# Output projection and first feed-forward matrix as three products of halves, in a transformer kernel

## The diff under test

The output projection and the first feed-forward matrix become three F32R products each: high weights by high data, high by low, low by high. Their weights are loaded into the space of the raw q, k and v weights; ScalarE copies the high halves and GpSimd subtracts, once a layer. The results' high half is the copy that ScalarE made before, their low half is a new subtraction of VectorE, two for each tile, and one for each sequence for the layer norm's output. The squares of q and k share two buffers where they had four, the squares of the layer norm share a buffer with its deviation, and mask and pick are stored once and read with a stride of zero. The first layer's q, k and v weights are loaded and split while the retention runs. In the retention's start the square and deviation of the first sequence go ahead of the decay tables.

```diff
@@ transformer_stage: buffers
-        wo = sb("wo", [128, PAIRS, 128])
-        w1 = sb("w1", [128, 2 * HID])
+        wraw, whi, wlo, wraw_loaded, whi_ready, wlo_ready = first
+        woraw = wraw[:, 0:INNER].rearrange("p (a b) -> p a b", b=128)
+        wohi = sb("wohi", [128, PAIRS, 128], F32R)
+        wolo = sb("wolo", [128, PAIRS, 128], F32R)
+        w1raw = wraw[:, INNER:INNER + 2 * HID]
+        w1hi = sb("w1hi", [128, 2 * HID], F32R)
+        w1lo = sb("w1lo", [128, 2 * HID], F32R)
-        mask = sb("mask", [128, 2, CH], BF16)
-        pick = sb("pick", [32, 2, CH], F32R)
+        mask = sb("mask", [128, 2, 2 * WIN], BF16)
+        pick = sb("pick", [32, 2, PAIRS], F32R)
-        sqr = sb("sqr", [128, 4, CH])
+        sqr = sb("sqr", [128, 2, CH])
-        ot = sb("ot", [128, PAIRS, 2 * TILE])
+        othi = sb("othi", [128, PAIRS, 2 * TILE], F32R)
+        otlo = sb("otlo", [128, PAIRS, 2 * TILE], F32R)
+        xnhi = sb("xnhi", [128, L], F32R)
+        xnlo = sb("xnlo", [128, L], F32R)
@@ SyncE, once a layer
-                    if 0 < l < DEPTH and rest == 2:
+                    if 0 <= l < DEPTH and rest == 0:
                         load_wo(l)
+                        load_w1(l)
@@ GpSimd: high halves come from two copies of ScalarE, high_wo and high_w1
+                    if 0 <= l < DEPTH and rest == 2:
+                        low_wo(l)
+                    if 0 <= l < DEPTH and rest == 5:
+                        low_w1(l)
@@ TensorE, score and shift
-                        nc.tensor.matmul(PS[e], identb[:, :], mask[:, min(n % TPS, 1), :], start=True, stop=False,
+                        nc.tensor.matmul(PS[e], identb[:, :],
+                                         mask[:, min(n % TPS, 1), :].unsqueeze(1).broadcast_to([128, PAIRS, 2 * WIN]),
+                                         start=True, stop=False,
-                        last = nc.tensor.matmul(PS[e], mt[:, :], pick[:, e, :], start=False, stop=True,
+                        last = nc.tensor.matmul(PS[e], mt[:, :],
+                                                pick[:, e, :].unsqueeze(2).broadcast_to([32, PAIRS, 2 * WIN]), start=False, stop=True,
@@ TensorE, output(h) and hidden(j, i)
                     for a in range(PAIRS):
-                        last = nc.tensor.matmul(bank(("wo", h))[:, 0:2 * TILE], wo[:, a, :], ot[:, a, :],
-                                                start=(a == 0), stop=(a == PAIRS - 1))
+                        for k, (wt, o) in enumerate(((wohi, othi), (wohi, otlo), (wolo, othi))):
+                            last = nc.tensor.matmul(bank(("wo", h))[:, 0:2 * TILE], wt[:, a, :], o[:, a, :],
+                                                    start=(a == 0 and k == 0), stop=(a == PAIRS - 1 and k == 2))
...
-                        nc.tensor.matmul(bank((kind, j, i))[0:HW[i], :], w1[:, at:at + HW[i]], xc[:, :],
-                                         start=True, stop=True).then_inc(turn_done, 1)
+                        for k, (wt, x) in enumerate(((w1hi, xnhi), (w1hi, xnlo), (w1lo, xnhi))):
+                            last = nc.tensor.matmul(bank((kind, j, i))[0:HW[i], :], wt[:, at:at + HW[i]], x[:, :],
+                                                    start=(k == 0), stop=(k == 2))
+                        last.then_inc(turn_done, 1)
@@ VectorE (low_xn(j), after normalize, is the same for xnlo and signals xn_ready)
+                def low_result(n, f):
+                    dve.wait_ge(othi_ready, 2 * n + f + 1)
+                    o = (slice(None), slice(4 * f, 4 * f + 4), slice(n % 2 * TILE, (n % 2 + 1) * TILE))
+                    nc.vector.tensor_tensor(otlo[o], bank(("on", n, f)).rearrange("p (i t) -> p i t", t=TILE),
+                                            othi[o].bitcast(FP32), ALU.subtract).then_inc(ot_ready, 1)
...
                         rotate(t + 2, 0)
                         rotate(t + 2, 1)
+                    if is_tile(t - 2):
+                        low_result(t - 2, 0)
+                        low_result(t - 2, 1)
+                    if is_tile(t + 2):
                         sum_squares(t + 2, 0)
                         rotate(t + 2, 2)
                         rotate(t + 2, 3)
@@ ScalarE
                 def square(n, i):
                     act.wait_ge(qk_done, 4 * n + i + 1)
-                    if i % 2 == 0 and n:
-                        act.wait_ge(ss_done, 2 * n - 1 + i // 2)
-                    nc.scalar.activation(sqr[:, i, :], PK[i % 2], ACT.Square).then_inc(sq_done, 1)
+                    if i % 2 == 0 and (n or i):
+                        act.wait_ge(ss_done, 2 * n + i // 2)
+                    nc.scalar.activation(sqr[:, i % 2, :], PK[i % 2], ACT.Square).then_inc(sq_done, 1)
...
+                    nc.scalar.activation(xnhi[:, :], xc[:, :], ACT.Identity, bias=lnb[:, 0:1],
+                                         scale=lng[:, 0:1]).then_inc(xnhi_ready, 1)
...
+                    if job(t, 4) is not None:
+                        affine(job(t, 4))
                     if is_tile(t):
                         copy_weights(t, 0)
                         copy_weights(t, 1)
-                    if job(t, 4) is not None:
-                        affine(job(t, 4))
@@ retention_stage (ScalarE, then GpSimd two sequences later; SyncE loads wraw behind the inputs)
+                    if p == 3 and b in (2, 3, 4):
+                        i = (1, 0, 2)[b - 2]
+                        act.wait_ge(wraw_loaded, 16)
+                        nc.scalar.activation(whi[:, i * INNER:(i + 1) * INNER], wraw[:, i * INNER:(i + 1) * INNER],
+                                             ACT.Copy).then_inc(whi_ready[i], 1)
@@ retention_stage, the first steps of ScalarE
+                nc.scalar.preload_act_table_set("natural_log_exp_and_others")
+                square_x(0)
+                act.wait_ge(gam_ready, 1)
+                nc.scalar.activation(gam[:, :], gam[:, :], ACT.Exp).then_inc(exps_done, 1)
+                inverse_deviation(0)
```

More of the change, by code:

```diff
@@ L100, in _, with retention_stage @@
                                          bias=eps[:, 0:1]).then_inc(std_done, 1)
-def retention_stage(nc, ps, sem, w, xn, xr, kept, ones, eps, ident):
+def retention_stage(nc, ps, sem, w, xn, xr, kept, ones, eps, ident, first):
+    wraw, whi, wlo, wraw_loaded, whi_ready, wlo_ready = first
     with ExitStack() as c:
@@ L168, in retention_stage @@
         prep = sem("ret_prep")
[L169 to L173, removed]
+        gam_ready = sem("ret_gam_ready")
+        exps_done = sem("ret_exps_done")
         tables_ready = sem("ret_tables_ready")
@@ L279, in _ @@
                     load_x(b)
+                sp.dma_start(wraw[:, :], w["tr_wqkv"][0:128, :]).then_inc(wraw_loaded, 16)
                 for b in range(SEQS):
@@ L341, in _ @@
                         residual(b - 1)
+                    if p == 3 and b in (4, 5, 6):
+                        i = (1, 0, 2)[b - 4]
+                        cols = slice(i * INNER, (i + 1) * INNER)
+                        pool.wait_ge(whi_ready[i], 1)
+                        nc.gpsimd.tensor_tensor(wlo[:, cols], wraw[:, cols], whi[:, cols].bitcast(FP32),
+                                                ALU.subtract).then_inc(wlo_ready[i], 1)
             @block.tensor
@@ L568, in _ @@
                         sum_squares(b + 1)
-                    if p == 2 and is_seq(b + 2):
+                    if p == 2 and 0 < b + 2 < SEQS:
                         correction(b + 2)
@@ L647, in copy_out @@
                     nc.scalar.activation(po[:, :], bank("out", b, 0), ACT.Copy).then_inc(out_read, 1)
[L649 to L653, removed]
+                nc.scalar.preload_act_table_set("natural_log_exp_and_others")
[3 more added lines that the diff above has]
+                inverse_deviation(0)
+                act.wait_ge(gam_ready, 2)
+                nc.scalar.activation(lng[:, :], gam[:, :], ACT.Ln).then_inc(exps_done, 1)
+                act.wait_ge(exps_done, 2)
                 for h in range(HEADS):
@@ L669, in _ @@
                         square(b + 1)
-                    if p == 0 and is_seq(b + 2):
+                    if p == 0 and 0 < b + 2 < SEQS:
                         square_x(b + 2)
@@ L1057, in _, with transformer_stage @@
                             exponential(u, i)
-def transformer_stage(nc, ps, sem, w, xa, ones, eps, ident):
+def transformer_stage(nc, ps, sem, w, xa, ones, eps, ident, first):
     with ExitStack() as c:
@@ L1073, in transformer_stage @@
         FIRST_PERIOD, PERIODS = -5, NT + 6
-        whi = sb("whi", [128, 3 * INNER], F32R)
-        wlo = sb("wlo", [128, 3 * INNER], F32R)
-        wraw = sb("wraw", [128, 3 * INNER])
-        wo = sb("wo", [128, PAIRS, 128])
-        w1 = sb("w1", [128, 2 * HID])
+        wraw, whi, wlo, wraw_loaded, whi_ready, wlo_ready = first
+        woraw = wraw[:, 0:INNER].rearrange("p (a b) -> p a b", b=128)
[4 more added lines that the diff above has]
```

(100 more changed lines are left out.)

35 lines of the change are left out of this document (17 added, 18 removed).

## What the kernel has to compute

```python
qkv = x @ Wqkv                     # 128 -> 3 * 1024, 16 heads of 64
q = l2norm(q) * qs;  k = l2norm(k) * ksc      # then rotated by position
sim = jnp.where(mask, -inf, q @ k.T * 8)      # windows of 32: own window and the one before
out = softmax(sim) @ v             # -> (tokens, 1024)
x = out @ Wo + x                   # 1024 -> 128
a, gate = jnp.split(layernorm(x) @ W1 + b1, 2, -1)   # 128 -> 2 * 341
x = a * gelu(gate) @ W2 + b2 + x
```

## Baseline

| | us |
|---|---|
| time, median of 3 runs | 4518.24 (4501.77 to 4518.69) |
| the profiled execution: its time, its span | 4515.73, 4513.5 |
| TensorE busy (matmul) | 4049.5, 90% |
| VectorE busy | 2952.2, 65% |
| ScalarE busy | 2690.6, 60% |
| GpSimd busy | 2415.2, 54% |
| a VectorE operation of 128x512 from PSUM (L1687) | 0.681 |
| a weight load of 128x128 for the output projection (L1546) | 0.190 |

### Its profile

How to read it: one execution, slowest core, us unless ns; L and a number is a source line. 1 busy time by engine, 2 the same in 40 slices (tenths; PEclk the granted TensorE clock), 3 DMA queues, 4 the chain that set the end, 5 groups by cost and what they waited for, 6 DMA issues and landing times. The chain is left out here.

```text
span 4513.5 us, 159955 instructions
## 1 busy us (share of the span) xinstructions
PE 4049.5 (90%) x69386; PEld 2706.1 (60%) x69386; DVE 2952.2 (65%) x4406; ACT 2690.6 (60%) x4867; POOL 2415.2 (54%) x2162
## 2 busy tenths in 40 slices
PE   6789999999999999999999999999999995588887
PEld 4556676666666666766666666666666662122223
DVE  4566666767666666666666666666666764477755
ACT  5455666666666666666666656666656663266665
POOL 3375656656566666566665656666666650211105
PEclk9989999999999999999999999999999997599978
DMA  0123222332222322223222232222232221211100
GB/s 27 54 59 82 61 69 60 77 81 66 64 63 69 87 70 62 70 58 97 64 63 64 63 88 66 71 63 67 65 79 60 68 62 31 42 26 25 28 11 23
DMA packets 163965, 271.59 MB, mean 60 GB/s; under 512 B 40228, under 2 KB 49444, under 8 KB 162244
## 3 DMA queue, kind: packets, MB, share of 16 engines
q1 hardware_dynamic: 163272, 261.39, 23.2%
HBM read 23.96 MB, written 4.19 MB: 6 GB/s over the span
## 5 line engine op out<-in xcount | busy, mean ns | idle before, releaser
L1377 POOL TENSOR_TENSOR tr_qm<-tr_qm,tr_qn 128x1024 f32<-128x1024 f32 x384 | 907.1, 2373 | 324.6 <-DVE tr_qn L1654 324.3
L1767 ACT ACTIVATE tr_sqr<-ps 128x512 f32<-128x512 f32 x768 | 457.3, 596 | 653.6 <-PE ps L1434 620.3
L1371 POOL TENSOR_TENSOR tr_qm<-tr_qm,tr_rn 128x1024 f32<-128x1024 f32 x384 | 723.8, 1906 | 15.1
L1434 PE MATMUL ps<-tr_whi,tr_xhi 128*128 128x512 f32 x1152 | 561.0, 487 | 34.4 <-POOL tr_wlo L1392 23.1
L1651 DVE TENSOR_TENSOR tr_qm<-ps,tr_rope 128x512 f32<-128x512 f32 x768 | 526.6, 686 | 74.8 <-ACT tr_sqr L1767 55.3
L1654 DVE TENSOR_TENSOR tr_qn<-ps,tr_rope 128x512 f32<-128x512 f32 x768 | 521.9, 680 | 0.0
L1536 PE MATMUL ps<-ident,tr_qm 128*128 128x128 f32 x3072 | 431.5, 281 | 55.8 <-ACT tr_pt L1793 47.5
L1662 DVE TENSOR_REDUCE tr_ss<-tr_sqr 128x16 f32<-128x1024 f32 x384 | 463.5, 1207 | 0.0
L1671 DVE TENSOR_REDUCE tr_nmx<-ps 128x8 f32<-128x512 f32 x384 | 247.3, 686 | 328.3 <-PE ps L1476 328.3
L1793 ACT ACTIVATE tr_pt<-ps 128x512 f32<-128x512 f32 x384 | 209.1, 595 | 421.5 <-PE ps L1503 421.5
L1434 PE MATMUL ps<-tr_wlo,tr_xhi 128*128 128x512 f32 x1152 | 458.7, 398 | 0.9 <-issue 0.9
(11 more groups left out here) (235 smaller groups left out, 7352.3 us busy)
## 6 DMA issues: line engine op xcount, KB each, us to landing
tr_v<-tr_tv SPq DMA_DIRECT2D x1152, 128.0 KB
tr_v<-tr_tv SPq DMA_DIRECT2D x672, 64.0 KB
tr_wraw<-in_tr_wqkv SPq DMA_DIRECT2D x6, 1536.0 KB
tr_xs<-xa SPq DMA_DIRECT2D x48, 128.0 KB, 2.4
tr_xf<-xa SPq DMA_DIRECT2D x48, 128.0 KB, 2.3
tr_xs<-xa SPq DMA_DIRECT2D x48, 127.8 KB, 3.0
tr_xf<-xa SPq DMA_DIRECT2D x48, 127.8 KB, 2.3
sm_qs<-sm_hi SPq DMA_DIRECT2D x64, 64.0 KB
```

Source lines behind the costliest of these rows:

```text
L1371: nc.gpsimd.tensor_tensor(x, x, rn[:, n % 2, i, :].unsqueeze(2).broadcast_to([128, HEADS, DH]), ALU.mult).then_inc(scaled, 1)
L1377: nc.gpsimd.tensor_tensor(x, x, qn[:, 2 * i:2 * i + 2, :], ALU.add).then_inc(add_done, 1)
L1434: last = nc.tensor.matmul(out, x[:, par, tokens], wt[:, col:col + CH], start=(k == 0), stop=(k == 2))
L1767: nc.scalar.activation(sqr[:, i, :], PK[i % 2], ACT.Square).then_inc(sq_done, 1)
```

## A guess before measuring

The prediction took TensorE to set the pace in the layers, VectorE counting only where TensorE waits. Projection 40 plus start 20 minus VectorE 20 gave 40 us saved: 4478 us, range 4420 to 4545; faster 0.63, same 0.19, slower 0.18.

## On the chip

Slower: a run takes 2.8% more time than it did.

The changed kernel took 4642.43 us (median of 4 runs, 4636.33 to 4645.41) against 4518.47 of the kernel before (4 runs): a ratio of 1.0281, 95% interval 1.0253 to 1.0308. It is 2.8% slower, where a gain of 0.9% was forecast. The profiled execution had a span of 4643.5 us.

A forecast was written before the change was run, and what follows sets the result against it.

The forecast's parts named there:

- VectorE's extra work: In the layers: two subtractions a tile, one a sequence, shared square buffers; 0.1 us TensorE waiting in each of 192 tiles, 20 us.
- The output projection in three passes: Per half, 24 fast passes at about 0.13 us, 3.2 us instead of 3.62; 96 times, about 40 us saved.
- The start: Projection's 23.1 us wait for split weights and variance product's 12.5 us for decay tables: 10 us off each, 20 us saved.
- The matrix itself: First feed-forward matrix in the layers: three fast passes cost 0.71 us against 0.70 in fp32, so it comes out even.
- The way to a slower kernel that the forecast named: Output projection: weight loads hold 256-column passes at 0.19 us, a half takes 4.6 us, about 90 us more; time near 4590 us.

## Looking back

### Why the prediction was wrong

**The cause.** A period is the time from one tile's score to the next; every fourth one also holds the first feed-forward matrix of a sequence, 48 times in all. The kernel got slower because in these periods the matrix now starts late. Its input has a new last part, the low half of the layer norm's output, and VectorE makes it by a subtraction that stands at the end of its queue of that period. TensorE, which sets the pace, started the matrix 14.77 us after the tile's score instead of 12.01 (medians), and after its idling ran at half clock. With this subtraction alone moved ahead of two normalizations the kernel took 4521.16 us instead of 4642.43. A second limit stood right behind it: ScalarE makes two copies of the layer norm's output, 1.57 us, ahead of the copies of the turned attention weights, on which TensorE's turning of q and k waits. With these two copies alone put earlier the kernel took 4630.27 us, since the subtraction still came last; with both put earlier, in the same format and with the same work, it took 4434.94 us.

**Its parts.** With both put earlier, the matrix starts 11.76 us after the score and the next score follows 7.49 us later (medians). The changed kernel has 14.77 and 9.06, the kernel before 12.01 and 8.13. So the late start is 14.77 - 12.01 = 2.76 us (132 us in 48 periods), and 9.06 - 7.49 = 1.57 us (75 us) lie behind the matrix's start, where passes run at half clock. The new format gives back 8.13 - 7.49 = 0.64 us (31 us). That is 176 us, and the period's mean grew by 48 x 3.66 = 176 us. What fills VectorE's queue ahead of the matrix, in the period that starts at 1965.65 us, is 1.28 us for the low halves of the results, 0.72 us of idling for squares in the shared buffers where it was 0.14, and 1.86 us for the subtraction itself, which takes 0.68 us where no GpSimd operation overlaps it; part of this was slack before. What the shared squares cost alone was not run.

**The step that failed.** The forecast charged VectorE's extra work as 0.1 us of waiting in each of 192 tiles, 20 us, because VectorE was busy for only two thirds of the time. The extra waiting was not spread: the periods without the matrix changed by -0.56 to +0.14 us, and each of those with it grew by 3.66 us. The busy share said that VectorE had room, and it has, since the same work in another order took 4434.94 us; it did not say where in the queue the one result stands for which TensorE waits. The forecast priced the subtraction (once a sequence) as load and missed that it is the last input of TensorE's next product. ScalarE's second copy of the layer norm's output had no term in it at all.

**The clock was not in the forecast either.** In the same period TensorE's granted clock was full until the second of two idle stretches and fell there:

```profile
1962.00:1977.50 15.50, 13.50 (x316) 10.31 (x314) 11.59 (x19) 8.92 (x18) 12.40 (x13) 1.00 0.26 63
1977.50:1985.50 8.00, 6.07 (x22) 4.79 (x23) 4.90 (x6) 4.18 (x7) 2.35 (x1) 0.59 0.00 0
```

In the columns, the window and its length come first and the granted clock is third from the end: 1.00 from 1962.0 to 1977.5 us, 0.59 from 1977.5 to 1985.5 us. The trace has it at half, 1.2 GHz instead of 2.4, from 1978.98 to 1985.81 us. TensorE had idled 1.89 us up to 1977.60 and idled 1.83 us up to 1980.58. Passes of 512 columns then stand 0.43 us apart instead of 0.23; nine of them at 0.20 us more are 1.8 us. This is not one period's accident: from the matrix's start to the next score the mean granted clock was 0.68 to 0.83 in each of the 46 periods measured, and 1.00 in each of the 46 in the kernel before and with both steps put earlier. With the subtraction alone earlier, where one idle stretch of 1.9 us is left, it was full in 23 and 0.80 to 0.90 in the other 23.

**What held.** The output projection in three passes was forecast at 40 us saved: its passes stand 0.118 us apart, not 0.13, and a half takes 2.83 us instead of 3.45, which is 60 us for 96. (The forecast had set out from 3.62 us, which runs to the end of the last pass; from start to start it was 3.45.) The periods that hold it got only 0.20 and 0.56 us shorter, 36 us; where the feed-forward also ends in the period, TensorE's new wait for that end (18.8 us in 46 times, 0.41 us each) took most of the rest. The start was forecast at 20 us and gave 17 us to the first score; in the four other kernels with the same start it was 15 to 24 us. With the first feed-forward matrix back in fp32 and all the rest of the change kept, the kernel took 4491.75 us, a ratio of 0.9934 to the kernel before, 26 us less. So for everything but this matrix the forecast's sign was right and its size near, but partly because two errors cancel: of about 77 us that the projection and the start gave, some 50 went into other waiting, where 20 had been charged. Only the 19 us of the new wait named above were traced.

**The matrix itself** was forecast to come out even (0.71 us for three passes, 0.70 for an fp32 product). At full clock it came out better, 0.64 us a sequence, and the trace shows a reason: the F32R passes that followed an fp32 product were held up. In the kernel before, one began at 2008.21 and the next at 2008.84, 0.63 us apart where 0.23 is usual.

**The way to a slower kernel that the forecast named**, passes of 256 columns held by their weight loads at 0.19 us, did not happen: it was 0.118 us from pass to pass, though a load lasts about 0.19 us in the trace. Its time of 4590 us was also added up short: 90 us more for the projection, 20 for VectorE and 20 less for the start give 4608 us.

**A wait in the list is not yet a cost.** TensorE's longest wait, for the copied attention weights (47.5 us before, 124.5 after), cost almost nothing as long as another wait ended later: with the two copies of the layer norm alone put earlier it fell to 57.8 us, the wait for the low half grew from 90.9 to 163.0 us, and the time moved only to 4630.27 us. With the subtraction early, the same wait was the next limit, and taking it away too brought the time from 4521.16 to 4434.94 us.

### What to carry to other kernels

When a change gives an engine work that another engine's next product needs, price the place in the queue and not the busy share: write down, for the period in question, what stands ahead of it and when the product could start, and do so for each engine that the product waits for. Small operations that feed the pacing engine go as early in their queues as their inputs allow; here two moves of a few lines turned 2.8% slower into 1.8% faster, and neither alone did. After a wait of the pacing engine look at its granted clock, since the work behind the wait may get dearer too: here 75 us on top of 132.

### What the runs showed of the hardware

In the changed kernel 46 of the 48 subtractions began while a GpSimd addition ran; they took a median of 1.87 us, and each ended 0.55 us after the addition did. In one period the addition ran from 1977.62 to 1979.97 us and the subtraction from 1978.66 to 1980.52. Moved ahead of that addition the subtraction took 0.68 us, and the addition, which began 0.16 us after it, took 2.75 us instead of 2.35. The Trainium skill says on its page "SBUF — State Buffer", section "Who interferes with whom", that a VectorE instruction with two SBUF inputs contends with a GpSimd instruction that reads SBUF, and that one with at most one SBUF input, outside the two-port performance modes, does not. The trace agrees on both: the low halves of the results, VectorE's other new subtraction, have one input from PSUM, and they kept their length in all 384 cases, of which 378 overlapped a GpSimd instruction:

```profile
L1740 DVE TENSOR_TENSOR tr_otlo<-ps,tr_othi x384: 677/680/693, 270.7 to 3875.2; 128x512 fp32r<-128x512 f32 x192
```

An F32R product of 256 columns costs half of one of 512 (0.118 and 0.23 us from start to start); the weight load of each, 0.19 us in the trace, adds nothing that can be seen.
